# Attention maxima one and a half head groups ahead instead of two

**Profiler page.** The page is one execution under the profiler, slowest core; times in us unless marked ns, Lnnn a source line. Parts: engine busy times, 40 slices in busy tenths (PEclk is TensorE's granted clock), DMA queues, the critical chain, the costliest instruction groups (busy, mean ns, idle before and its releaser), DMA issues.

```text
span 234.8 us, 4188 instructions; the slowest of 8 cores (230.7 to 234.8 us)
## 1 busy us (share of the span) xinstructions
PE 216.2 (92%) x1600; PEld 159.8 (68%) x1600; DVE 153.7 (65%) x247; ACT 117.0 (50%) x192; POOL 76.4 (33%) x83
## 2 busy tenths in 40 slices
PE   5579999996899999999999999989998999999991
PEld 1358888764677775565666666554774999999980
DVE  7668496973359846778888888828177367454235
ACT  6466872132012335688786676587534855421122
POOL 8629889092000000103711610211202793600002
PEclk9979999999799999999999999999999999999997
DMA  7998379879988671071740400214049920000002
GB/s 126 272 329 273 105 213 243 199 186 225 154 271 220 187 225 43 3 261 22 254 134 11 138 1 0 79 61 138 0 160 302 372 109 0 3 0 0 4 0 89
DMA packets 13696, 31.78 MB, mean 135 GB/s; under 512 B 2184, under 2 KB 5448, under 8 KB 13548
## 3 DMA queue, kind: packets, MB, share of 16 engines
q1 hardware_dynamic: 13676, 31.50, 47.4%
HBM read 25.47 MB, written 5.90 MB: 134 GB/s over the span
## 4 chain that ended last, share of the span: by engine, by line
PE 80%; DVE 7%; ACT 5%; issue 3%; DMA 2%; POOL 1%; SPq 0%; POOLq 0%; DVEq 0%; ACTq 0%
PE ps_gu L1171 14%; PE ps_qk L950 13%; PE ps_s L1047 9%; PE ps_y L1076 9%; PE ps_m L1014 9%; PE ps_t L960 8%; PE ps_d L1180 6%; ACT prob L641 3%; PE ps_m L1128 3%; DMA xs<-in_x 2%; DVE neg L781 2%; PE ps_m L1019 2%; PE ps_a L984 1%; PE ps_m L1027 1%; PE ps_m L1076 1%
## 5 line engine op out<-in xcount | busy, mean ns | idle before, releaser
L641 ACT ACTIVATE prob<-ps_s 128x512 f32<-128x512 f32 x96 | 51.2, 603 | 20.3 <-PE ps_s L1047 20.3
L781 DVE TENSOR_REDUCE neg<-ps_m 128x1 f32<-128x1024 f32 x32 | 38.7, 1221 | 16.7 <-PE ps_m L1019 16.5
L512 POOL TENSOR_SCALAR_AFFINE_SELECT prob<-prob 128x512 f32<-128x512 f32 x16 | 10.3, 642 | 96.0 <-ACT prob L641 96.0
L1047 PE MATMUL ps_s<-q_op,k_op 128*128 128x256 f32 (+1 forms) x128 | 34.8, 372 | 1.8 <-ACT prob L641 1.8
L1014 PE MATMUL ps_m<-k_op,q_op 128*128 128x512 f32 x96 | 30.5, 399 | 3.5 <-issue 3.0
L1047 PEld LDWEIGHTS ps_s<-q_op,k_op 128*128 128x128 f32 x128 | 19.2, 190 | 7.2 <-ACT prob L641 4.7
L1076 PE MATMUL ps_y<-prob,v 128*17 128x128 f32 (+1 forms) x480 | 23.9, 324 | 0.0
L778 DVE TENSOR_REDUCE neg<-ps_m 128x2 f32<-128x1024 f32 x16 | 19.6, 1223 | 5.0 <-PE ps_m L1019 5.0
L1014 PEld LDWEIGHTS ps_m<-k_op,q_op 128*128 128x128 f32 x96 | 16.8, 189 | 7.7 <-issue 3.3
L454 POOL TENSOR_TENSOR w_l<-w_raw,w_h 128x1536 fp32r<-128x1536 f32 x5 | 19.5, 3917 | 6.9 <-ACT w_h L558 4.2
L903 DVE TENSOR_TENSOR hf<-sl,ps_gu 128x256 f32<-128x256 f32 x11 | 4.6, 421 | 18.6 <-PE ps_gu L1171 18.6
(11 more groups left out here) (162 smaller groups left out, 437.8 us busy)
## 6 DMA issues: line engine op xcount, KB each, us to landing
w_raw<-in_w_ffn SPq DMA_DIRECT2D x11, 768.0 KB, 8.1
k_op<-k_parts SPq DMA_DIRECT2D x24, 256.0 KB, 4.0
xs<-in_x SPq DMA_DIRECT2D x8, 256.0 KB, 7.6
wqk_raw<-in_wqk SPq DMA_DIRECT2D x4, 512.0 KB, 10.7
k_parts<-part_h SPq DMA_DIRECT2D x4, 512.0 KB, 5.7
k_parts<-part_l SPq DMA_DIRECT2D x4, 512.0 KB, 5.7
q_op<-q_parts SPq DMA_DIRECT2D x12, 128.0 KB, 4.4
table<-in_tables SPq DMA_DIRECT2D x1, 1024.0 KB, 11.9
```

The lines of the kernel that those rows point to most:

```text
L641: act.activation(prob[:, w % NPROB, pair], ps_s[:, (y - 1) % NS], ACT.Exp, scale=D ** -0.5).then_inc(s_exp, 1)
L781: nc.vector.tensor_reduce(neg[:, n % 2, which, pair, 1:2], ps_m[:, e % 2].rearrange("p b n -> p (b n)"), axis=AX.X, op=ALU.max, negate=Tru ...
L1047: last = nc.tensor.matmul(to, k_op[n % NBUF][:, pair, j * P:(j + 1) * P], q_op[:, :, PAIRS * n + pair, lo:QW], start=True, stop=True)
```

**Timings so far.**

- median of 3 runs: 235.82 us (235.49 to 236.33)
- the profiled execution's own time: 236.53 us
- its span, slowest core: 234.8 us (cores 230.7 to 234.8)
- PE busy: 216.2 us, 92%
- DVE busy: 153.7 us, 65%
- ACT busy: 117.0 us, 50%
- PE's share of the chain that ended last: 80%

**Task.**

```python
scores = jnp.einsum('bhqd,bhkd->bhqk', q, k) / jnp.sqrt(jnp.asarray(hd, x.dtype))
scores = jnp.where(causal, scores, jnp.asarray(-jnp.inf, x.dtype))
attn = jax.nn.softmax(scores, axis=-1)
y = jnp.einsum('bhqk,bhkd->bhqd', attn, v)
...
x = x + _layernorm(attention(_layernorm(x)))
x = x + _layernorm(ffn(_layernorm(x)))
```

**Patch.** Three of group 1's six maxima leave the value stage, so that nine entries stand there besides the first turn. In group n the first three steps now carry the last three maxima of group n + 1 and the other three steps the first three of group n + 2; so group 6 (the seventh) has three maxima, where it had none. The turn of group n + 1 moves from the third step to the fourth (u counts from 0).

```diff
-BESIDE_V = [[], [], [], M0[0:1], M0[1:2], M0[2:3], M0[3:4], M0[4:5], M0[5:6], M1[0:1], [("turn", 0)] + M1[1:2], M1[2:3], M1[3:4], M1[4:5], M1[5:6], []]
+BESIDE_V = [[], [], [], M0[0:1], M0[1:2], M0[2:3], M0[3:4], M0[4:5], M0[5:6], M1[0:1], [("turn", 0)], M1[1:2], [], M1[2:3], [], []]
...
-    if u == 2 and n + 1 < NSUB:
+    if u == 3 and n + 1 < NSUB:
         return [("turn", n + 1)]
...
+def maxima_beside(n, u):
+    half = NST // 2
+    return maxima_of(n + 1)[half + u:half + u + 1] if u < half else maxima_of(n + 2)[u - half:u - half + 1]
+
+
 def beside_step(n, u):
-    return small_of(n, u) + maxima_of(n + 2)[u:u + 1]
+    return small_of(n, u) + maxima_beside(n, u)
...
-                for entry in maxima_of(n + 2)[u:u + 1]:
+                for entry in maxima_beside(n, u):
                     put(entry)
```

**After the run.** Slower: a run takes 3.4% more time than it did.

The changed kernel took 243.93 us (median of 4 runs, 242.51 to 244.31) against 235.66 us: the ratio is 1.0339, 95% interval 1.0288 to 1.0391, so it is slower by 8.3 us. The prediction said 243.8 us.

The account below looks back on a forecast made before the run. The prediction took TensorE to set the pace where the change acts. Its terms, -1.7 + 1.2 + 8.8 - 0.7 + 0.4 = +8.0 us, gave 243.8 us, between 241.5 and 246.3; slower by over 0.3% had chance 0.94.

Parts of the forecast that it names:

- Three entries leave the value stage, 1.7 us: Value stage, where TensorE is busy 26.33 of 26.40 us: three entries at 0.56 us each go, saving about 1.7 us.
- They come back in group 6 for 1.2 us, part of it in waits for ScalarE: Group 6: the removed work returns; some 0.4 us fills TensorE's waits for ScalarE (0.28 us in two steps), adding 1.2 us.
- Seven stops of 1.25 us, 8.8 us: At the turn in seven groups: TensorE stands still about 1.25 us for VectorE's reduction of the last maximum, 8.8 us.
- ScalarE's slack gives 0.7 us back in groups 0 and 6: Groups 0 and 6: ScalarE's slack makes up perhaps 0.7 us of the 8.8 us of stops.
- The turned rows have a step less and may be late, 0.4 us: Turned rows have one step less to reach q_op: up to 1 us, most likely ahead of group 7; 0.4 us summed.
- The strongest way out, that buffered scores hide the stop: Every group: buffered scores and later products let another engine set the pace; only 0.5 us gain left, 235.3 us.

**Why the time rose by 8 us: the stop was foreseen, what its place costs by itself was not.**

The main cause: in seven of the eight groups TensorE stands still for 1.41 us, 9.9 us in all, at the turn, because the entry just ahead of it is a maximum whose reduction on VectorE must first end, and no other work of TensorE lies between them in its order. Attention grew from 77.7 to 88.5 us on every core, the value stage fell from 29.1 to 26.9 us, the rest stayed; the kernel went from 235.66 to 243.93 us (predicted 243.8). The lead is how far ahead of its scores a group's maxima are put: twelve entries beside the values before, nine in the change. The runs show how the stop follows from the work that lies between a maximum in the third (or second) step and the entry that has to wait for its reduction:

| what lies between | entry that waits | stop, us | attention, us |
|---|---|---|---|
| nothing (the change) | turn | 1.41 | 88.5 |
| one step's scores (scores moved ahead of the turn) | turn | 0.88 | 86.05 |
| turn and one step's scores (old lead, the turn alone in the fourth step) | next maximum | 0.74 (groups 1 to 5) | 82.9 |
| products of 1.06 us (ten entries beside the values, turn in the third step) | turn | 0.41 to 0.53 | 81.95 |
| nothing (group 0 of the same kernel, which has no products there) | turn | 1.41 | the same |
| products and more (eleven entries beside the values, turn in the third step; before) | none in groups 1 to 6 | 0 | 77.6; 77.7 |

Attention also holds up to three more maxima in group 6, so its column is not the stops alone.

Point by point:

- *Three entries leave the value stage, 1.7 us.* Right in kind, too small: 2.2 us (29.1 to 26.9), 0.73 us an entry instead of the 0.56 us read from an entry in attention.
- *They come back in group 6 for 1.2 us, part of it in waits for ScalarE.* Right in kind, smaller: group 6 grew by 2.31 us, 1.41 to 1.6 of it the stop (the next point has the two figures), so 0.7 to 0.9 us. TensorE waited for ScalarE in three of its steps before, 0.83 us in all and not in the two that the prediction names, and in one after, 0.27 us.
- *Seven stops of 1.25 us, 8.8 us.* The mechanism held; the term was mis-sized. A stop takes 1.41 us: the reduction's 1.23 us (114.52 to 115.75), 0.03 us ahead of it, and 0.14 us from its end to the turn's start, which the sum left out; seven are 9.9 us. A stop costs a little more than its idle time, as the matmuls around it no longer overlap: before, the scores started 0.20 us before the matmuls ahead of them ended in the profile (115.20 against 115.40). From the start of the mask's matmuls to that of the scores it is 1.72 us (114.20 to 115.92) instead of 0.09 us (115.11 to 115.20), 1.63 us more, and groups 1 to 5 grew by 1.54 to 1.64 us each. The Trainium skill, page "VectorE: DVE Perf Modes", section "The TRN2 errata — SBUF-src ops pay a fixed extra latency per instruction", gives (N + 151) / 0.96 ns for an fp32 tensor_tensor add. Carried over as an estimate to this reduction of 1024 elements, another operation and one that reads PSUM, it makes 1.22 us, close to the 1.22 to 1.23 us of the traces.
- *ScalarE's slack gives 0.7 us back in groups 0 and 6.* The size came out near, the reason did not. Group 0 grew by only 0.58 us, but TensorE waits for ScalarE there in neither kernel. It had a stop at VectorE already: 0.47 us ahead of its third step's maximum, which the change removed. The 0.8 us that group 0 is below a whole stop and the 0.9 us that groups 1 to 5 are together above 1.41 us each nearly cancel.
- *The turned rows have a step less and may be late, 0.4 us.* This term was zero: the shortest way from a turn to the next group's scores, 4.69 us, shows no wait. With the turn one step later still, TensorE did wait for the rows, 3.9 us in five places, 1.05 us at the last group. The deadline is real and lies just behind the place that the change chose.
- *The strongest way out, that buffered scores hide the stop.* It did not come: ScalarE too waited longer for scores, 30.5 us instead of 20.3 in all, so it was starved and not the pace.

That the total came within 0.1 us of the forecast is in part luck: attention grew by 10.8 us where the terms make 9.7, and the value stage fell by 2.2 us where they have 1.7.

The step that was missed is what makes the fourth step dear. The prediction laid the whole cost to the turn's need of the maximum just ahead. But with the old lead and only the turn moved to the fourth step, so that it needs no such maximum, the kernel took 239.84 us, attention 82.9 us: a move to this place costs 5.2 of the 10.8 us even without that need. The entries share two PSUM buffers, a turn fills one, and the maximum behind it must wait for the buffer of the maximum ahead; products, which would cover the reduction, stand only in every second step, and the third has none. That a third buffer would remove this wait was not run. In the changed kernel it does not come on top: there the turn has waited for the same reduction already. The other 5.6 us are what the lead adds at that place: the wait moves ahead of the scores, which then cover nothing (0.55 to 0.57 us in each of groups 0 to 5), and group 6, 2.3 us longer than in that kernel, gets a stop and three maxima that it does not have there. A shorter lead is no cause by itself: with eleven entries beside the values and the turn in the third step the kernel took 233.97 us, ratio 0.9934 (0.9894 to 0.9975), with attention at 77.6 us.

The Trainium skill, page "Perfetto Trace Analysis", section "Optimizing Tensor Performance", advises to rotate independent matmul groups through PSUM banks so that one group's evacuation overlaps the next one's matmuls. The traces agree where products and more follow the maximum (no stop in groups 1 to 6 of the kernel before), and show the bound: two rotating buffers hide only as much of a reduction as there is work up to the next entry that needs it or its buffer. The section "Optimization Strategy" of the same page of the Trainium skill says that the same gap repeating on the engine that should be saturated can mean too few buffers for the next tile; the five stops of 0.74 us at the maximum behind the turn, in the kernel with the turn alone moved, are such a gap.

**What to carry to other kernels.**

When an entry that needs another engine's answer is moved, add up the in-order work that lies between the question and the first instruction that needs the answer, or its buffer, and compare it with the answer's time and the hand-over (here 1.41 us in all); what is missing is a stop, it costs a little more than its idle time (here some 1.6 us for 1.41), and it repeats in every round. Look for the buffer as well as for the data: a quick entry that shares a ring of two buffers puts its successor behind its predecessor's reader. Move such an entry behind the longest block of independent work, and check that its result still arrives before it is used.

**What the runs showed that was not expected.**

Single cores take 1.6 us longer than the others in the value stage, before and after, and each had a lower granted clock just behind its wait for the first maximum. Before, core 1 waited 2.95 us there (the profile names no releaser), and its windows around that wait are:

```profile
55.00:60.00 5.00, 2.05 (x9) 1.42 (x8) 0.65 (x3) 0.60 (x1) 0.00 (x0) 1.00 1.10 185
60.00:65.00 5.00, 5.00 (x21) 3.95 (x19) 2.21 (x3) 0.47 (x1) 0.00 (x0) 0.66 1.06 175
```

TensorE was busy 2.05 of 5 us, and in the 5 us after that its granted clock was 0.66, so for a part of them it ran at 1.2 instead of 2.4 GHz; the stage took 30.7 us there against 29.1 us. In the profiled execution of the changed kernel core 7 showed the same after a wait of 2.9 us (0.66 from 60 to 65 us, 28.5 against 26.9 us) and was the slowest of all. The length of the wait does not decide it alone: before, core 7 waited 2.06 us, showed 0.81 from 60 to 65 us and took 30.8 us, while core 6 waited 2.58 us, kept 1.00 and took 29.1 us. What else does stays open. So one wait ahead of the change's place can move the total by as much as two entries do, and stages of like cores say more than totals.
